# Attention with a mixture of experts on one core: the experts' lower clip and product in one VectorE instruction

## Chip, core and metric

The kernel runs on one core of a Trainium2 chip. The metric is the time of one execution on the device in microseconds (us). PE is the TensorE matmul engine, PEld its weight loads, DVE is VectorE, ACT is ScalarE, POOL is GpSimd, SP is SyncE, which here issues the transfers.

## What is computed

Eight batches of 512 rows of 128 values, float32 throughout:

```python
xn = layernorm(x)                              # x: (8, 512, 128)
s  = attention(xn)                             # 16 heads of 8, rope on Q and K, causal softmax, W_O
t  = xn * rsqrt(mean(xn * xn) + 1e-5) * norm_scale
logits = t @ gate_w + gate_b                   # 8 experts
top_v, top_i = top_k(logits, 2); probs = softmax(top_v)
# of each expert, weighted by probs for the rows that chose it:
h  = t @ w1 + b1                               # 128 -> 512
x_glu = minimum(h[..., ::2], 7.0)
x_lin = clip(h[..., 1::2], -7.0, 7.0)
hid   = x_glu * sigmoid(1.702 * x_glu) * (x_lin + 1.0)
y  = hid @ w2 + b2                             # 256 -> 128
out = x + s * silu(xn + sum of the two weighted y)
```

## The kernel before

Each engine runs one program, written by hand, and they meet at semaphores. `timeline()` (L71) lays out when a piece of work is issued: iteration `i` has 40 steps `k`, and for every step there is a list of named events. Every engine walks through all steps in the same order (`steps()`, L193) and issues its part of each event, so the order on every engine is fixed by this table and by the branch for the event's name. An engine never passes over an instruction that waits.

**Attention.** Batch b uses iteration b. In each step PE computes one piece of the transposed scores (L953) for batch i and, at the step's end, one piece of the plain scores (L982) for batch i + 1. Of the latter DVE takes the row maxima (`row_maxima`, L786 to L797), also at the end of its step; PE may run two steps ahead of them, since there are two S banks (the wait on `max_done`, L976). ACT takes exponentials of the former (L600); POOL zeroes the masked triangle in most batches (event "sel", L522); PE multiplies by the values (L1020). Keys and queries of the batch after next are projected (L1049), rotated on DVE (L850) and cut into three bf16 parts by `cut()` (L345 to L355, on POOL but for batch 2, with two casts on ACT), which go out to DRAM and back through SP's queue.

**Experts.** Routing sorts the rows by expert into 72 slots of 128 rows (`NF`). The scatter through POOL (L550) ends at about 155 us, and then slots run in iterations 1 to 5, 15 to an iteration, beside the attention. Slot n begins at step `k = (n % 15) * 40 // 15`:

- SP loads its rows `xs` five steps earlier (L449), ACT copies its expert's weights to `chosen` (L661), PE transposes the rows (event "F", L1085) and ACT copies them out (L668);
- k + 2 and k + 3: PE computes the gated and then the linear half of h into one bank (L1092, L1028);
- k + 3 (event "H2"): DVE reads both halves out of the bank. `glu` = min(h + bias, 7) in two instructions of 128x128 (L857), `lin` in two more (L861). `lin` is clipped there before its bias is added, to limits from which the bias has been taken off: two columns per half of the weights, `LIN_LO` and `LIN_HI`;
- k + 4: ACT takes tanh of `glu` (L673);
- k + 4 (event "lift"): POOL adds bias + 1 (`LIN_B`) to `lin`, two instructions of 128x128 (L538), and multiplies it by `glu`, one of 128x256 (L542), in place;
- k + 6 (event "glu"): DVE makes `hid` = (tanh + 1) * `lin` (L871), in place, after waits for `tanh_done` and `prod_done`; the factor 0.5 of the sigmoid is in the weights;
- k + 8, in the "F" of slot n + 3: PE multiplies `hid` by the second weights (L1080), ACT copies the result out, SP writes it to `y_d`.

When all slots are done POOL gathers the results by row (L564), and the mixing with the attention's output on DVE and ACT ends the kernel. The event "bias" (L831) makes the columns `LIN_LO`, `LIN_HI` and `LIN_B` once, in iteration 0.

Of the kernel before, what the change touches and what calls it, by code (L numbers as in the profile page):

```python
# [11 lines left out]
ALU = mybir.AluOpType  # L12
# [4 lines left out]
P = 128  # L17
# [9 lines left out]
LIMIT, ALPHA, EPS, THETA = 7.0, 1.702, 1e-5, 10000.0  # L27
# [15 lines left out]
LIFT_AT = 4  # L43
# [7 lines left out]
W1_AT, W2_AT, B2_AT, B1_AT = 0, 2 * I, 2 * I + 2 * D, 2 * I + 2 * D + D // 2  # L51
W_COLS = B1_AT + 8
GLU_B, LIN_LO, LIN_HI, LIN_B = (B1_AT + 2 * n for n in range(4))
# [6 lines left out]
XBUF, FBUF, HBUF, WBUF = 5, 3, LAG, LAG + 1  # L60
# [10 lines left out]
def timeline():  # L71
# [5 lines left out]
    at = {i: [[] for _ in range(STEPS)] for i in range(-2, B + 2)}  # L77

    def put(i, k, name, which):
        at[i + k // STEPS][k % STEPS].append((name, which))  # L80
# [4 lines left out]
    for b in range(B):  # L85

        i = b - 2
# [48 lines left out]
    for n in range(NF + LAG):  # L136
        i, k = 1 + n // SLOTS, (n % SLOTS) * STEPS // SLOTS
        if n < NF:
            put(i, k - XLOAD_AHEAD, "xload", n)
            put(i, k - 1, "wcopy", n)  # L140
            put(i, k + H_AT, "H", n)
            first(i, k + H_AT + 1, "H2", n)
            put(i, k + TANH_AT, "tanh", n)
            put(i, k + LIFT_AT, "lift", n)
            put(i, k + GLU_AT, "glu", n)
        put(i, k, "F", n)
        if n >= LAG:
            put(i, k + 1, "yout", n)
# [58 lines left out]
def build(nc, x_h, wq_h, wv_h, wo_h, cos_h, sin_h, scale_h, gate_w_h, gate_b_h, w1_h, b1_h, w2_h, b2_h, out_h):  # L207
    ctx = ExitStack()
    with ctx:
# [3 lines left out]
        def sem(name):  # L213
            return ctx.enter_context(nc.semaphore(name))
# [74 lines left out]
        def dram(name, shape, dt=F32):  # L289
# [35 lines left out]
        slot_copied, halves_read, tanh_done, prod_done, hid_done, lin_biased = (sem(n) for n in (  # L325
            "slot_copied", "halves_read", "tanh_done", "prod_done", "hid_done", "lin_biased"))
# [148 lines left out]
        def _(pool):  # L475
# [37 lines left out]
            for i, k, events in steps():  # L513
                for name, a in events:
# [18 lines left out]
                    elif name == "lift":  # L533

                        pool.wait_ge(halves_read, 2 * (a + 1))
                        for c in range(2):
                            at = slice(P * c, P * (c + 1))
                            nc.gpsimd.tensor_scalar(lin[:, a % HBUF, at], lin[:, a % HBUF, at],  # L538
                                                    chosen[:, a % WBUF, LIN_B + c:LIN_B + c + 1], None,
                                                    ALU.add).then_inc(lin_biased, 1)  # L540
                        pool.wait_ge(lin_biased, 2 * (a + 1))
                        nc.gpsimd.tensor_tensor(lin[:, a % HBUF, :], lin[:, a % HBUF, :], glu[:, a % HBUF, :],  # L542
                                                ALU.mult).then_inc(prod_done, 1)
# [136 lines left out]
        def _(dve):  # L680
            n_r = [0]

            def link(ins):

                n_r[0] += 1
                ins.then_inc(r_dve, 1)
                dve.wait_ge(r_dve, n_r[0])
# [111 lines left out]
            for i, k, events in steps():  # L799
                for name, a in events:  # L800
# [30 lines left out]
                    elif name == "bias":  # L831

                        lin_b = b1[:, :, 2:4]
                        v.tensor_scalar(weights[:, :, LIN_HI:LIN_HI + 2], lin_b, -1.0, LIMIT, ALU.mult, ALU.add)
                        link(v.tensor_scalar(weights[:, :, LIN_B:LIN_B + 2], lin_b, 1.0, None, ALU.add))
                        link(v.tensor_scalar(weights[:, :, LIN_LO:LIN_LO + 2], lin_b, -1.0, -LIMIT, ALU.mult, ALU.add))

# [13 lines left out]
                    elif name == "H2":  # L851
# [8 lines left out]
                        for c in range(2):  # L860
                            ins = v.tensor_scalar(lin[:, a % HBUF, P * c:P * (c + 1)], src[:, I + P * c:I + P * (c + 1)],  # L861
                                                  w[:, LIN_LO + c:LIN_LO + c + 1], w[:, LIN_HI + c:LIN_HI + c + 1],
                                                  ALU.max, ALU.min)
                        ins.then_inc(halves_read, 1)
                    elif name in ("sum", "rest", "low") and a in CUT_BY_DVE:
                        cut(nc.vector, dve, name, a)
                    elif name == "glu":
# [287 lines left out]
```

## Time and profile before

| | |
|---|---|
| Time, median of 3 runs | 591.52 us (587.86 to 595.41) |
| The profiled execution | 590.32 us, of which the span of instructions is 588.5 us |
| Mean granted TensorE clock of the profiled execution | 0.925 |
| Largest groups on DVE | row maxima L795, 240.4 us busy, and their accumulator reads 73.0 us |
| Largest group on ACT | exponentials L600, 188.6 us |
| Largest groups on PE | plain scores L982, 133.1 us; transposed scores L953, 104.3 us |

Busy time counts an engine's instructions while they run; an idle time is put down to the engine whose signal ended it. Instructions on one engine overlap a little, so the sum of the durations is above the busy time. The chain is the work that ended last, followed back from the last instruction. The rows on which the prediction rests have a section of their own below.

### The profile page before, as it was taken

What the parts mean: (1) busy time and instruction counts of PE and PEld (TensorE: products, weight loads), DVE (VectorE), ACT (ScalarE), POOL (GpSimd) and SP (SyncE); (2) the same over time, 40 slices, a digit from 0 to 9 for tenths busy, and PEclk for the clock granted to TensorE, in tenths of its full rate; (3) what the DMA queues carried; (4) which work ended last, traced back from release to release, by engine and by line L of the source; (5) the groups of instructions that cost most, each with busy time, mean ns of one, the idle gap of its engine ahead of it and who ended that gap; (6) DMA issues with size and microseconds to landing.
All of it is one profiled execution on the core that took longest, in us unless ns stands there. A gap on an engine that the chain in (4) does not pass through costs nothing.

```text
span 588.5 us, 11831 instructions
## 1 busy us (share of the span) xinstructions
PE 472.5 (80%) x3638; PEld 300.8 (51%) x3690; DVE 481.4 (82%) x1775; ACT 353.0 (60%) x679; POOL 390.0 (66%) x511
## 2 busy tenths in 40 slices
PE   0390765977499999989999989989999987877874
PEld 0280211433275666666676666666676654333532
DVE  7938897788587989889897979889897986897563
ACT  0236010564475877686876867686876865555862
POOL 9341387777456967597666867597666867777750
PEclk9985755889799999999999999999999999998997
DMA  9957927316221334206321444206331435454562
GB/s 275 343 196 144 229 90 157 111 52 177 75 74 37 110 92 92 64 25 164 70 74 38 112 85 90 64 26 164 72 72 37 113 90 139 119 163 127 149 172 72
DMA packets 71817, 67.02 MB, mean 114 GB/s; under 512 B 9499, under 2 KB 63387, under 8 KB 69659
## 3 DMA queue, kind: packets, MB, share of 16 engines
q1 hardware_dynamic: 67659, 57.87, 37.4%
q0 software_dynamic: 4096, 8.40, 5.0%
q8 instruction: 30, 0.49, 0.4%
q14 instruction: 32, 0.26, 0.2%
HBM read 37.78 MB, written 28.45 MB: 113 GB/s over the span
## 4 chain that ended last, share of the span: by engine, by line
PE 30%; DVE 28%; POOL 18%; issue 12%; DMA 7%; SPq 2%; ACT 2%; ACTq 0%; DVEq 0%; POOLq 0%
POOL sorted_d L550 11%; DVE bank L795 9%; PE bank L1020 7%; DVE lin L861 4%; PE bank L982 4%; PE bank L1049 4%; PE bank L1092 3%; PE bank L953 3%; PE bank L1080 3%; DVE glu L857 2%; DMA xs<-sorted_d 2%; DVE rowmax L795 2%; DMA xall<-xn_d 2%; PE bank L1070 2%; PE bank L1028 2%
## 5 line engine op out<-in xcount | busy, mean ns | idle before, releaser
L795 DVE CUSTOM_DVE_ANT_0 bank<-bank,mask 128x512 f32<-128x512 f32 (+3 forms) x512 | 240.4, 515 | 41.3 <-PE bank L982 39.8
L600 ACT ACTIVATE probs<-bank 128x512 f32<-128x512 f32 x320 | 188.6, 603 | 96.5 <-PE bank L963 64.1
L982 PE MATMUL bank<-ks,qs 96*128 96x512 bf16 (+3 forms) x512 | 133.1, 323 | 43.6 <-DVE rowmax L795 28.4
L538 POOL TENSOR_SCALAR lin<-lin,xall 128x128 f32<-128x128 f32 x144 | 90.7, 640 | 82.2 <-DVE lin L861 82.2
L953 PE MATMUL bank<-qs,ks 128*128 128x384 bf16 (+3 forms) x460 | 104.3, 297 | 3.6 <-ACT probs L600 2.0
L982 PEld LDWEIGHTS bank<-ks,qs 96*128 96x128 bf16 x512 | 45.7, 102 | 95.9 <-DVE rowmax L795 61.2
L1020 PE MATMUL bank<-probs,vs 128*16 128x512 f32 (+3 forms) x1024 | 84.3, 449 | 2.0 <-ACT probs L600 0.7
L550 POOL DMA_INDIRECT sorted_d<-xall,index x64 | 62.8, 981 | 19.1 <-issue 19.1
L795 DVE DVE_READ_ACCUMULATOR2_ANT rowmax<- 128x1 f32 x512 | 73.0, 143 | 0.0
L661 ACT COPY xall<-weights 128x840 f32 x72 | 64.2, 892 | 7.6 <-DMA sorted_d<-xall,index 6.1
L953 PEld LDWEIGHTS bank<-qs,ks 128*128 128x128 bf16 x512 | 47.7, 99 | 35.0 <-issue 4.7
L522 POOL TENSOR_SCALAR_AFFINE_SELECT probs<-probs 128x384 f32<-128x384 f32 (+1 forms) x120 | 56.0, 498 | 9.5 <-ACT probs L600 9.5
L564 POOL DMA_INDIRECT xall<-y_d,index x48 | 47.6, 993 | 15.1 <-issue 14.2
L542 POOL TENSOR_TENSOR lin<-lin,glu 128x256 f32<-128x256 f32 x72 | 52.5, 730 | 6.0
L1092 PE MATMUL bank<-slot,xall 128*128 128x128 f32 x288 | 47.0, 286 | 9.5 <-issue 4.9
L861 DVE TENSOR_SCALAR lin<-bank,xall 128x128 f32<-128x128 f32 x144 | 52.0, 404 | 0.0
L668 ACT COPY slot<-bank 128x256 f32<-128x256 f32 (+1 forms) x75 | 27.6, 368 | 40.6 <-PE bank L1085 37.5
L1092 PEld LDWEIGHTS bank<-slot,xall 128*128 128x128 f32 x288 | 39.3, 190 | 21.4 <-issue 12.2
L1020 PEld LDWEIGHTS bank<-probs,vs 128*16 128x16 f32 x1024 | 23.8, 97 | 49.7 <-issue 44.7
L1080 PE MATMUL bank<-xall,lin 128*128 128x128 f32 x288 | 45.8, 282 | 0.7
L1028 PE MATMUL bank<-slot,xall 128*128 128x128 f32 x288 | 43.6, 274 | 0.8
L857 DVE TENSOR_SCALAR glu<-bank,xall 128x128 f32<-128x128 f32 x144 | 43.7, 346 | 0.0
(157 smaller groups left out, 718.3 us busy)
## 6 DMA issues: line engine op xcount, KB each, us to landing
parts_d<-parts SPq DMA_DIRECT2D x8, 768.0 KB
ks<-parts_d SPq DMA_DIRECT2D x96, 64.0 KB
sorted_d<-probs SPq DMA_DIRECT2D x4, 1152.0 KB, 8.6
xs<-sorted_d SPq DMA_DIRECT2D x72, 64.0 KB, 2.2
y_d<-slot SPq DMA_DIRECT2D x72, 64.0 KB, 1.5
xall<-in_x SPq DMA_DIRECT2D x16, 256.0 KB, 4.6
xp<-xnT_d SPq DMA_DIRECT2D x14, 256.0 KB, 4.7
qs<-parts_d SPq DMA_DIRECT2D x16, 192.0 KB
```

What stands on the lines that cost most here:

```text
L522: nc.gpsimd.affine_select(out=blk, in_=blk, compare_op=ALU.is_ge, fill=0.0, base=0, pattern=[[0, blk.shape[1]], [1, P]], channel_multiplie ...
L538: nc.gpsimd.tensor_scalar(lin[:, a % HBUF, at], lin[:, a % HBUF, at], chosen[:, a % WBUF, LIN_B + c:LIN_B + c + 1], None, ALU.add).then_in ...
L550: nc.gpsimd.indirect_dma_start(out=sorted_d, out_offset=bass.IndirectOffsetOnAxis(ap=index[:, s, t:t + 1], axis=0), in_=xall[:, t, :], in_ ...
L600: nc.scalar.activation(dst, src, ACT.Exp, scale=float(DH) ** -0.5).then_inc(exp_done, 1)
L661: nc.scalar.copy(chosen[:, a % WBUF, :], src).then_inc(weights_chosen, 1)
L795: ins = v.tensor_tensor_reduce(out=scores, in0=scores, in1=mask[:, S - w:S], scale=1.0, scalar=LEAST, op0=ALU.add, op1=ALU.max, accum_out= ...
L861: ins = v.tensor_scalar(lin[:, a % HBUF, P * c:P * (c + 1)], src[:, I + P * c:I + P * (c + 1)], w[:, LIN_LO + c:LIN_LO + c + 1], w[:, LIN_ ...
L953: ins = nc.tensor.matmul(out[:, col:col + w], ks[par][:, h, P * kt:P * (kt + 1)], qs[par][:, h, P * kt:S], start=(n == 0 or not by_pe), st ...
L982: ins = nc.tensor.matmul(out[:, col:col + w], qs[par][0:MROW, h, P * qt:P * (qt + 1)], ks[par][0:MROW, h, 0:w], start=True, stop=True, ski ...
L1020: ins = nc.tensor.matmul(bank[32 * c:32 * c + VC, PV_BANK, P * kt:S], vs[:, kt, HG * g + c, :], probs[:, g % 2, c, PT_AT[kt]:PT_AT[kt] + w ...
L1080: nc.tensor.matmul(dst[:, Y_AT], hid[:, a % HBUF, P * c:P * (c + 1)], w[:, W2_AT + D * c:W2_AT + D * (c + 1)], start=(c == 0), stop=False)
L1092: nc.tensor.matmul(dst[:, P * c:P * (c + 1)], w[:, P * c:P * (c + 1)], slot[:, a % FBUF, X_AT], start=True, stop=True)
```

## The change

The event "lift" and its three POOL instructions are gone. The linear half is now first given its bias + 1 and its upper limit, 8.0, in the two DVE instructions that read it from the bank; these take one pointer scalar and an immediate where they had two pointer scalars. A new event "prod" at k + 5 has one DVE instruction of 128x256 that takes the maximum with -6.0 and multiplies by `glu`. `tanh`, "glu" and all else stand where they did. The columns `LIN_LO` and `LIN_HI` are no longer made or copied, so the weights of an expert have 836 columns instead of 840. In the changed file the row maxima are at L784, the read of `glu` at L843, that of `lin` at L847, the product at L855 and `hid` at L861.

```diff
--- before.py
+++ after.py
@@ -40,7 +40,7 @@
 UNITS = 5
 H_AT = 2
 TANH_AT = 4
-LIFT_AT = 4
+LIFT_AT = 5
 GLU_AT = 6
 IN_6 = 4
 SPACING = 9
@@ -49,8 +49,8 @@
 
 
 W1_AT, W2_AT, B2_AT, B1_AT = 0, 2 * I, 2 * I + 2 * D, 2 * I + 2 * D + D // 2
-W_COLS = B1_AT + 8
-GLU_B, LIN_LO, LIN_HI, LIN_B = (B1_AT + 2 * n for n in range(4))
+W_COLS = B1_AT + 4
+GLU_B, LIN_B = (B1_AT + 2 * n for n in range(2))
 
 
 NF = (B * S * 2) // P + E
@@ -141,7 +141,7 @@
             put(i, k + H_AT, "H", n)
             first(i, k + H_AT + 1, "H2", n)
             put(i, k + TANH_AT, "tanh", n)
-            put(i, k + LIFT_AT, "lift", n)
+            put(i, k + LIFT_AT, "prod", n)
             put(i, k + GLU_AT, "glu", n)
         put(i, k, "F", n)
         if n >= LAG:
@@ -322,8 +322,8 @@
             "mT_copied", "v_copied", "aT_copied", "s_copied", "s_out"))
         xs_in = [sem(f"xs_in{n}") for n in range(XBUF)]
         y_out = [sem(f"y_out{n}") for n in range(FBUF)]
-        slot_copied, halves_read, tanh_done, prod_done, hid_done, lin_biased = (sem(n) for n in (
-            "slot_copied", "halves_read", "tanh_done", "prod_done", "hid_done", "lin_biased"))
+        slot_copied, halves_read, tanh_done, prod_done, hid_done = (sem(n) for n in (
+            "slot_copied", "halves_read", "tanh_done", "prod_done", "hid_done"))
         c_in, s_in, mix_step, mix_tanh, out_done = (sem(n) for n in ("c_in", "s_in", "mix_step", "mix_tanh", "out_done"))
         gathered = [sem(f"gathered{n}") for n in range(YBUF)]
 
@@ -530,17 +530,6 @@
                         nc.gpsimd.memset(weights[:, :, B2_AT:B1_AT], 0.0).then_inc(stacks_made[1], 1)
                         pool.wait_ge(stacks_made[1], 4)
                         nc.gpsimd.memset(vs[:, :, :, DH:DH + 1], 1.0).then_inc(stacks_made[1], 1)
-                    elif name == "lift":
-
-                        pool.wait_ge(halves_read, 2 * (a + 1))
-                        for c in range(2):
-                            at = slice(P * c, P * (c + 1))
-                            nc.gpsimd.tensor_scalar(lin[:, a % HBUF, at], lin[:, a % HBUF, at],
-                                                    chosen[:, a % WBUF, LIN_B + c:LIN_B + c + 1], None,
-                                                    ALU.add).then_inc(lin_biased, 1)
-                        pool.wait_ge(lin_biased, 2 * (a + 1))
-                        nc.gpsimd.tensor_tensor(lin[:, a % HBUF, :], lin[:, a % HBUF, :], glu[:, a % HBUF, :],
-                                                ALU.mult).then_inc(prod_done, 1)
                     elif name == "scatter":
                         if a == 0:
                             pool.wait_ge(routed, 1)
@@ -831,10 +820,7 @@
                     elif name == "bias":
 
                         lin_b = b1[:, :, 2:4]
-                        v.tensor_scalar(weights[:, :, LIN_HI:LIN_HI + 2], lin_b, -1.0, LIMIT, ALU.mult, ALU.add)
                         link(v.tensor_scalar(weights[:, :, LIN_B:LIN_B + 2], lin_b, 1.0, None, ALU.add))
-                        link(v.tensor_scalar(weights[:, :, LIN_LO:LIN_LO + 2], lin_b, -1.0, -LIMIT, ALU.mult, ALU.add))
-
                         link(v.tensor_scalar(b2_raw[:, :], b2_raw[:, :], 2.0, None, ALU.mult))
                         link(v.tensor_copy(b2_parts[:, 0, :], b2_raw[:, :]))
                         link(v.tensor_tensor(b2_raw[:, :], b2_raw[:, :], b2_parts[:, 0, :], ALU.subtract))
@@ -859,11 +845,15 @@
                         ins.then_inc(halves_read, 1)
                         for c in range(2):
                             ins = v.tensor_scalar(lin[:, a % HBUF, P * c:P * (c + 1)], src[:, I + P * c:I + P * (c + 1)],
-                                                  w[:, LIN_LO + c:LIN_LO + c + 1], w[:, LIN_HI + c:LIN_HI + c + 1],
-                                                  ALU.max, ALU.min)
+                                                  w[:, LIN_B + c:LIN_B + c + 1], 1.0 + LIMIT, ALU.add, ALU.min)
                         ins.then_inc(halves_read, 1)
                     elif name in ("sum", "rest", "low") and a in CUT_BY_DVE:
                         cut(nc.vector, dve, name, a)
+                    elif name == "prod":
+
+                        dve.wait_ge(halves_read, 2 * (a + 1))
+                        v.scalar_tensor_tensor(lin[:, a % HBUF, :], lin[:, a % HBUF, :], 1.0 - LIMIT, glu[:, a % HBUF, :],
+                                               ALU.max, ALU.mult).then_inc(prod_done, 1)
                     elif name == "glu":
 
                         dve.wait_ge(tanh_done, a + 1)
```

DVE's order about the end of slot 39, in iteration 3, before. L857 and L861 are the reads of slot 40, L795 the row maxima and L871 makes `hid` of slot 39:

```order
887 L857 TENSOR_SCALAR glu<-bank,xall 128x128 x2
888 L861 TENSOR_SCALAR lin<-bank,xall 128x128 x2
889 L795 ISA bank,rowmax<-bank,mask 128x256
890 L795 ISA rowmax 128x1
891 L795 ISA bank,rowmax<-bank,mask 128x256
892 L795 ISA rowmax 128x1
893 L871 SCALAR_TENSOR_TENSOR lin<-tanh_g,lin 128x256
894 L795 ISA bank,rowmax<-bank,mask 128x512
895 L795 ISA rowmax 128x1
896 L795 ISA bank,rowmax<-bank,mask 128x384
```

The same place now; here L843 and L847 read slot 40, L855 is the new product, first of slot 39 and at the end of slot 40, and L861 makes `hid` of slot 39:

```order
924 L843 TENSOR_SCALAR glu<-bank,xall 128x128 x2
925 L847 TENSOR_SCALAR lin<-bank,xall 128x128 x2
926 L855 SCALAR_TENSOR_TENSOR lin<-lin,glu 128x256
927 L784 ISA bank,rowmax<-bank,mask 128x256
928 L784 ISA rowmax 128x1
929 L784 ISA bank,rowmax<-bank,mask 128x256
930 L784 ISA rowmax 128x1
931 L861 SCALAR_TENSOR_TENSOR lin<-tanh_g,lin 128x256
932 L784 ISA bank,rowmax<-bank,mask 128x512
933 L784 ISA rowmax 128x1
934 L855 SCALAR_TENSOR_TENSOR lin<-lin,glu 128x256
```

The product came in behind the reads of the next slot, five rows ahead of the `hid` of its own slot, and the next product one row maximum after that.

POOL's order in iteration 1, before. L522 are the selects of "sel", L538 and L542 are "lift", L349, L352 and L355 the three parts of the cut:

```order
52 L522 AFFINE_SELECT probs<-probs 128x3x128 x2
53 L522 AFFINE_SELECT probs<-probs 128x2x128
54 L349 TENSOR_TENSOR qk<-qk,qk_sin 128x1024
55 L538 TENSOR_SCALAR lin<-lin,xall 128x128 x2
56 L542 TENSOR_TENSOR lin<-lin,glu 128x256
57 L352 TENSOR_TENSOR qk<-qk,parts 128x1024
58 L522 AFFINE_SELECT probs<-probs 128x3x128 x2
59 L522 AFFINE_SELECT probs<-probs 128x2x128
60 L538 TENSOR_SCALAR lin<-lin,xall 128x128 x2
61 L542 TENSOR_TENSOR lin<-lin,glu 128x256
62 L355 TENSOR_TENSOR parts<-qk,parts 128x2x512
63 L538 TENSOR_SCALAR lin<-lin,xall 128x128 x2
```

The same place now:

```order
42 L522 AFFINE_SELECT probs<-probs 128x3x128 x2
43 L522 AFFINE_SELECT probs<-probs 128x2x128
44 L349 TENSOR_TENSOR qk<-qk,qk_sin 128x1024
45 L352 TENSOR_TENSOR qk<-qk,parts 128x1024
46 L522 AFFINE_SELECT probs<-probs 128x3x128 x2
47 L522 AFFINE_SELECT probs<-probs 128x2x128
48 L355 TENSOR_TENSOR parts<-qk,parts 128x2x512
```

Between the selects and the parts of the cut nothing of the slots is left; their order among themselves is the same.

## Rows read from the trace of the kernel before

**Rows 1.** Page, part 1: engine, busy us, share of the span, instructions (x).
```profile
PE 472.5 (80%) x3638; PEld 300.8 (51%) x3690; DVE 481.4 (82%) x1775; ACT 353.0 (60%) x679; POOL 390.0 (66%) x511
```

**Rows 2.** Chain that ended last, whole span: start us, us, what.
```profile
369.43 0.72 DVE lin L861 x2
...
434.88 0.72 DVE lin L861 x2
```

**Rows 3.** Stretches: from:to, length, busy (instructions) of PE, PEld, DVE, ACT, POOL; clock, DMA.
```profile
388.00:454.00 66.00, 61.90 (x512) 44.20 (x521) 58.69 (x228) 50.26 (x98) 47.61 (x74) 1.00 0.35 81
```

**Rows 4.** The chain from 388 to 454 us: shares by line, then pieces: start, us, what.
```profile
by line: DVE bank L795 17.4%; PE bank L1020 10.9%; DVE lin L861 8.9%; PE bank L982 7.5%; PE bank L1092 7.4%; issue 6.9%; PE bank L1080 6.7%; PE bank L1049 5.8%; DVE glu L857 4.8%; PE bank L953 4.3%; PE bank L1028 4.3%; DVE rowmax L795 3.2%;
...
402.05 0.57 DVE bank L795
...
408.17 0.39 PE bank L982 x2
...
415.07 0.43 DVE bank L795
...
424.91 0.38 PE bank L1057 x4
...
436.24 0.63 PE bank L1066 x4
```

**Rows 5.** DVE in four stretches: length, busy (instructions), clock, DMA share, GB/s.
```profile
396.78:402.05 5.27, 5.07 (x19) 1.00 0.64 202
408.17:415.07 6.90, 4.61 (x18) 1.00 0.32 81
424.91:429.98 5.07, 4.84 (x19) 1.00 0.57 92
436.24:453.79 17.55, 14.00 (x51) 1.00 0.15 40
```

**Rows 6.** Groups: line, engine, operation, out<-in, count | busy us, mean ns | idle before <-releaser.
```profile
L538 POOL TENSOR_SCALAR lin<-lin,xall 128x128 f32<-128x128 f32 x144 | 90.7, 640 | 82.2 <-DVE lin L861 82.2
...
L542 POOL TENSOR_TENSOR lin<-lin,glu 128x256 f32<-128x256 f32 x72 | 52.5, 730 | 6.0
L861 DVE TENSOR_SCALAR lin<-bank,xall 128x128 f32<-128x128 f32 x144 | 52.0, 404 | 0.0
...
L857 DVE TENSOR_SCALAR glu<-bank,xall 128x128 f32<-128x128 f32 x144 | 43.7, 346 | 0.0
...
L871 DVE SCALAR_TENSOR_TENSOR lin<-tanh_g,lin 128x256 f32<-128x256 f32 x72 | 33.1, 459 | 0.2 <-issue 0.2
```

**Rows 7.** The xs transposes L1085: what the engine sat idle for (us, times).
```profile
  DMA xs<-sorted_d: 3.9, 5
```

**Rows 8.** L871 over the whole span: duration ns, min/median/max.
```profile
L871 DVE SCALAR_TENSOR_TENSOR lin<-tanh_g,lin x72: 415/420/764, 169.4 to 480.3; 128x256 f32<-128x256 f32 x72
```

**Rows 9.** DVE in order of time: start us, us, engine, line, operation.
```profile
418.66 0.61 DVE L857 TENSOR_SCALAR glu<-bank,xall 128x128 f32<-128x128 f32 x2
419.18 0.73 DVE L861 TENSOR_SCALAR lin<-bank,xall 128x128 f32<-128x128 f32 x2
419.82 0.70 DVE L795 CUSTOM_DVE_ANT_0 bank<-bank,mask 128x512 f32<-128x512 f32 x1
...
420.93 0.42 DVE L871 SCALAR_TENSOR_TENSOR lin<-tanh_g,lin 128x256 f32<-128x256 f32 x1
421.26 0.56 DVE L795 CUSTOM_DVE_ANT_0 bank<-bank,mask 128x384 f32<-128x384 f32 x1
```

**Rows 10.** POOL and DVE about 396.6 us, in order of time.
```profile
394.92 2.13 POOL L355 TENSOR_TENSOR parts<-qk,parts 128x1024 bf16<-128x1024 f32 x1
...
396.57 0.75 DVE L871 SCALAR_TENSOR_TENSOR lin<-tanh_g,lin 128x256 f32<-128x256 f32 x1
```

## Prediction

> **What bounds the kernel now.** The page comes first [rows 1]: DVE is busy for 481.4 us and PE for 472.5 us of 588.5, about the same, POOL for 390.0 us. The totals decide nothing. The change touches the slots of the experts, which lie between about 158 and 485 us, and that part is periodic: the same piece of the chain, the clip of one slot, stands at 369.43 and at 434.88 us, one iteration of 65.45 us apart [rows 2]. In a stretch of 66.00 us PE is busy for 61.90, DVE for 58.69 and POOL for 47.61 us, at a granted TensorE clock of 1.00, the 2.4 GHz level [rows 3]. PE has 4.1 us to spare, DVE 7.3 us, POOL 18.4 us.
>
> Two engines as full as this are told apart by the chain of work. In that iteration it changes sides [rows 4]: it lies on DVE from 402.05 to 408.17 us and from 415.07 to 424.91, and on PE from 408.17, from 424.91 and from 436.24 on. Read over the whole iteration, PE holds it in the four stretches of [rows 5], 34.8 us, and for 2.1 us at the ends, and DVE for the other 29.1 us. Where PE holds it, DVE's gaps are found: 0.20 us of 5.27, 2.29 of 6.90, 0.23 of 5.07 and 3.55 of 17.55, together 6.3 of its 7.3 us. In the code the coupling is the pair of S banks: PE may be two steps ahead of the row maxima and no more.
>
> POOL bounds nothing here. It waited 82.2 us for DVE's clipped half, and the consumer of its product, L871, was never held by it: 0.2 us of idle time ahead of 72 of them, and that from another cause [rows 6].
>
> **The change, part by part.**
>
> *The three POOL instructions.* 144 with 90.7 us and 72 with 52.5 us [rows 6], 143.2 us of POOL's busy time, go. As nobody on the chain waited for the product, their direct worth is nothing. Indirectly they stand ahead of POOL's part in cutting the next batch's keys and queries, and the transfers behind that cut share SP's queue with the xs loads. PE's waits for xs loads are 3.9 us in 5 cases in the whole span [rows 7]. This is the most that an earlier POOL can give back, and nothing the least. I take 1 us, since an iteration that gets longer for another reason hides such a wait too.
>
> *The new product on DVE.* It is a scalar_tensor_tensor of 128x256 f32 from two SBUF tiles, as L871 is: same operation, shape, type and memories. L871 has a median of 420 ns and a maximum of 764 [rows 8], a mean of 459 [rows 6]. What it takes from DVE is less, as instructions overlap: one starts at 420.93 and the next at 421.26, so 0.33 us [rows 9]. The mean is 39 ns over the median because of a few long ones that lie beside POOL's work, as the 0.75 us at 396.57, which began under POOL's L355 [rows 10]. The selects and cuts on POOL stay, so the new product meets them too, and I add 0.04 us. Here the Trainium skill, "GPSIMD Engine Reference", Specifications, agrees with the row: it says that GpSimd contends for its SBUF interfaces with DVE instructions that have two SBUF inputs.
>
> *The clip.* Before, L861 takes two pointer scalars; now it takes one and an immediate, which is L857's form exactly (one PSUM source of 128x128, ADD then MIN). L857 has a mean of 346 ns, L861 404 [rows 6]; the pair of L857 takes 0.52 us to the next start (418.66 to 419.18) and the pair of L861 0.64 (419.18 to 419.82) [rows 9]. So I expect 0.12 us less a slot; the bounds are 0 and 0.12.
>
> *The order.* DVE's product stands a step ahead of L871. In 43 of 72 cases it comes right behind a row maximum, in 19 behind the clip pair of the next slot, never behind its own, and three or more rows ahead of the L871 that needs it. Its wait is for work of its own engine that ended long before, and no wait is added. Behind it in the queue stand the row maxima, for which PE waits, so what reaches PE is its length and nothing more. ScalarE's weight copy has 836 columns instead of 840 and "bias" has two small instructions less; neither is on the chain: nothing.
>
> *The sum.* Per slot DVE gets 0.33 + 0.04 - 0.12 = 0.25 us more, for 72 slots 18.0 us. An iteration has 15 slots, so DVE's 58.69 us become about 62.4 of 66: it would fit if every gap were of use. The clip L861 holds 8.9% of the chain of that iteration [rows 4], 5.9 us, which at 0.64 us a pair is nine of the 15 slots. I take it that the products of these nine fall into DVE's stretches too. They count in full: 9 x 0.25 = 2.25 us. The other six fall into PE's stretches, where they add 1.5 us against gaps of 6.3 us, and I count them at nothing; if that cover were gone they would cost those 1.5 us. 72 slots are 4.8 iterations: 4.8 x 2.25 = 10.8 us. Less 1 us from POOL it is +9.8. The profiled execution took 590.3 us (span 588.5 and 1.8 around it), so it would take 600.1; the median of the three runs is 1.2 us above that execution, and I say 601.
>
> *A rule that speaks against this change.* The rows show a row maximum of 512 columns at 0.70 us and one of 384 at 0.56 [rows 9]: 0.14 us for 128 columns, 0.28 for 256. L871 with 256 columns takes 0.42, so it too goes at about one column after the other. The Trainium skill, "Vector Engine (DVE) Microarchitecture Reference", Points that are easy to get wrong, states that a scalar_tensor_tensor with two non-bf16 SBUF sources has half the throughput. By that the product would take 0.28 us more than L871 does. The trace speaks against it, as L871 is itself such an instruction.
>
> **The rivals.**
>
> *DVE becomes the only bound (slower by more).* If the clip stays at 0.64 us (the second pointer was not what made it longer), a slot costs 0.37 us. If PE's stretches don't absorb their six slots, because a delay is handed on through the two S banks, all slots count. The first alone gives 4.8 x 9 x 0.37 = 16.0 us, or 606; the second alone 18.0, or 608; both 72 x 0.37 = 26.6, or 617. A product at half the pace would add 43 x 0.28 = 12 us to my sum, or 613; its share in this case is small, 0.03. For it: two of PE's stretches have gaps of only 0.20 and 0.23 us. Against: the other two have 5.8 us. It decides from the point where an iteration gains over 3 us.
>
> *Room in the gaps and a better release (faster).* If the product goes wholly into DVE's gaps (15 x 0.37 = 5.6 of 7.3 us), what is left is the shorter clip, 4.8 x 9 x 0.12 = 5.2 us, and the xs waits, 3.9 us: 590.3 - 9.1 = 581. It decides if DVE's stretches of the chain have hidden room. [rows 9] speak against that: there each instruction begins before its forerunner's record ends. It would be faster, yet by 1.5% only.
>
> *The change pays for itself.* The clip and the xs waits against nine products an iteration, 16.0 - 5.2 - 3.9 = +6.9 us, or 598: no case of its own, it lies in my range.
>
> **How the numbers follow.** My forecast has 0.55, around 601, itself between 596 and 606. The first rival has 0.30 (606 to 617, most of it below 612), the faster one 0.12 (581 to 590), and 0.03 is left for what I don't see. The range that leaves 2 in 10 out is 590 to 612. About 2% (12 us) is what a measurement of this kernel can tell from no change; from 591.5, slower by over 2% is above 603.3. That takes nearly all of the first rival and a fifth of the forecast: 0.39. Faster by over 2%, below 579.7, is beyond even the second rival: 0.05. The same: 0.56.
>
> **What would show it.** In the profile of the changed kernel: POOL busy for about 247 us; the product near 0.42 us in the median and 0.33 from start to start; the second clip near 346 ns (if it is 404, that term is wrong); DVE busy for about 62.4 us in 66; an iteration of about 67.7 us where it had 65.45; DVE's gaps in PE's stretches smaller, but there. Above 68.5 us the six slots were not absorbed. At 65.5 or below DVE's stretches had room, and the forecast is wrong in its main step. If the granted clock in the slots falls from 1.00, something else has happened.

## The result, and the profile after

The changed kernel takes 616.4 us (613.95 to 618.37) against 591.9 us: slower by 3.8%, ratio 1.038 [1.034, 1.043], 24.5 us more. The forecast was 601 us with a range from 590 to 612, so the time lies above it. Page part 1 of the changed kernel, to set against [rows 1]:

```profile
PE 478.2 (78%) x3638; PEld 303.5 (49%) x3690; DVE 512.6 (84%) x1845; ACT 356.3 (58%) x679; POOL 250.6 (41%) x295
```

POOL is busy for 250.6 us, as forecast (247). DVE has 512.6 us, 31.2 more, where the sum had 18.0. The stretches of two iterations, from the start of one batch's first rotation on DVE (L836) to that of the next; columns as in [rows 3]:

```profile
319.98:390.08 70.10, 62.01 (x512) 44.16 (x518) 64.52 (x240) 50.37 (x96) 17.89 (x27) 1.00 0.30 76
390.08:460.79 70.71, 62.94 (x511) 44.80 (x518) 64.58 (x240) 50.38 (x96) 18.33 (x27) 0.98 0.31 75
```

An iteration takes 70.1 to 71.8 us, 70.7 in the mean of four, where in the kernel before the same four take 65.8 in the mean (65.3 to 66.6). One of those before:

```profile
242.11:307.98 65.87, 61.65 (x511) 44.05 (x518) 58.10 (x225) 49.66 (x96) 47.33 (x72) 1.00 0.33 81
```

DVE is busy for 64.5 us of an iteration where it was for 58.1. 4.8 iterations times 4.9 us is 23.4 us, so nearly all of the loss lies in the slots. In the second of the two iterations above the granted clock is 0.98, not 1.00.

The groups on DVE and POOL, columns as in [rows 6]:

```profile
L843 DVE TENSOR_SCALAR glu<-bank,xall 128x128 f32<-128x128 f32 x144 | 43.6, 345 | 0.8 <-PE bank L1018 0.8
L847 DVE TENSOR_SCALAR lin<-bank,xall 128x128 f32<-128x128 f32 x144 | 43.2, 342 | 0.0
L861 DVE SCALAR_TENSOR_TENSOR lin<-tanh_g,lin 128x256 f32<-128x256 f32 x72 | 42.8, 594 | 0.0
...
L855 DVE SCALAR_TENSOR_TENSOR lin<-lin,glu 128x256 f32<-128x256 f32 x72 | 37.7, 524 | 0.0
...
L355 POOL TENSOR_TENSOR parts<-qk,parts 128x1024 bf16<-128x1024 f32 x7 | 15.3, 2181 | 1.2 <-ACT parts L621 1.2
```

The second clip L847 went from 404 ns to 342, the size of its twin L843: that term came as forecast. But the product L855 has a mean of 524 ns, not 460, and `hid`, which the change leaves alone, went from 459 to 594 (L871 before, L861 now). Both still have a median of 418 to 420 ns, so a few long ones make the mean. Here they are, with what POOL and PE did, in order of time (start us, us, engine, line):

```profile
399.94 2.47 POOL L349 TENSOR_TENSOR qk<-qk,qk_sin 128x1024 f32<-128x1024 f32 x1 [1.02 <-DVE qk_sin L836]
...
400.83 1.86 DVE L855 SCALAR_TENSOR_TENSOR lin<-lin,glu 128x256 f32<-128x256 f32 x1
...
403.56 2.13 POOL L352 TENSOR_TENSOR qk<-qk,parts 128x1024 f32<-128x1024 f32 x1 [1.16 <-ACT parts L618]
...
404.26 1.71 DVE L861 SCALAR_TENSOR_TENSOR lin<-tanh_g,lin 128x256 f32<-128x256 f32 x1
...
409.45 2.13 POOL L355 TENSOR_TENSOR parts<-qk,parts 128x1024 bf16<-128x1024 f32 x1
...
409.85 2.01 DVE L861 SCALAR_TENSOR_TENSOR lin<-tanh_g,lin 128x256 f32<-128x256 f32 x1
...
411.78 0.42 DVE L784 CUSTOM_DVE_ANT_0 bank<-bank,mask 128x256 f32<-128x256 f32 x1
...
412.01 1.19 PE L1070 MATMUL bank<-xall,lin 128*128 128x128 f32 x4 [1.86 <-DVE lin L861]
```

The first product takes 1.86 us, the two `hid` 1.71 and 2.01. Each began while POOL was inside one of its three 128x1024 instructions of the cut, and each ended 0.28 us after that instruction did: L349 ended at 402.41 and the product at 402.69, L352 at 405.69 and `hid` at 405.97, L355 at 411.58 and `hid` at 411.86. [rows 10] show such a meeting of the kernel before. It ended in the same way, 0.27 us after L355, but as it began late the wait was short. The kernel before has five of them, all with L355 and each with 0.47 or 0.48 us of it left. The changed kernel has thirteen, five of the product and eight of `hid`, with 1.43 to 1.73 us left. In the chain (start, us, what) the third of them and PE's wait for it stand one behind the other:

```profile
409.42 0.52 DVE lin L847 x2
409.93 1.94 DVE lin L861
411.87 0.14 issue
412.01 1.19 PE bank L1070 x4
```

The same stall recurs with the iterations. Counted as (mean - 0.42 us) x 72 over the product and `hid`, stalls were 2.8 us in the kernel before and are 7.5 + 12.5 = 20.0 us now. Of these the thirteen meetings with the cut make 18.4 us and meetings with the selects L522 the rest. PE's waits grew with them; the first line is from the kernel before, the others from the changed one:

```profile
PE bank L982 <- DVE rowmax L795: 28.4, 54, 3.7
...
PE bank L972 <- DVE rowmax L784: 43.7, 75, 3.9
...
PE bank L1070 <- DVE lin L861: 10.7, 8, 1.9
```

The waits for the row maxima grew from 28.4 to 43.7 us; the wait of L1070 is new. In this iteration the clock falls too. The last column but two is the granted clock; PE is busy for 2.79 of 5 us between 408 and 413, and then the clock is down at 0.77 although PE is full again. The first line shows the same place of the iteration before:

```profile
338.00:343.00 5.00, 2.78 (x20) 2.09 (x20) 4.92 (x16) 3.37 (x6) 3.44 (x4) 1.00 0.14 39
...
397.00:403.00 6.00, 4.89 (x40) 3.00 (x33) 4.67 (x13) 3.83 (x7) 3.82 (x4) 1.00 0.08 22
403.00:408.00 5.00, 3.57 (x28) 2.95 (x29) 4.97 (x16) 3.79 (x9) 2.13 (x1) 1.00 0.04 13
408.00:413.00 5.00, 2.79 (x18) 2.25 (x17) 4.93 (x16) 3.25 (x6) 3.45 (x4) 0.89 0.14 39
413.00:418.00 5.00, 4.64 (x40) 2.82 (x39) 4.90 (x19) 2.70 (x6) 0.00 (x0) 0.77 0.03 8
418.00:424.00 6.00, 5.77 (x52) 4.02 (x52) 5.26 (x24) 4.60 (x10) 1.53 (x3) 1.00 0.80 221
```

Between 413 and 418 PE thus ran in part at the 1.2 GHz level. The clock fell in two of the four iterations read (means of 0.95 and 0.98), where the kernel before had 1.00 in all four. But an iteration earlier PE was busy for just as little, 2.78 of 5 us, and the clock stayed at 1.00. So these rows do not show that the idle time brought it down.

### The profile page after: what moved, and what is told of

The parts are those of the page before. It is cut to its first block, busy times and chain, and to the rows that moved or that the text cites. A ratio compares the mean times of both kernels' runs of the same rounds, so it can differ in the third digit from the quotient of the medians.

```text
span 613.4 us, 11685 instructions
## 1 busy us (share of the span) xinstructions
PE 478.2 (78%) x3638; PEld 303.5 (49%) x3690; DVE 512.6 (84%) x1845; ACT 356.3 (58%) x679; POOL 250.6 (41%) x295
## 4 chain that ended last, share of the span: by engine, by line
PE 35%; DVE 28%; POOL 14%; issue 13%; DMA 5%; ACT 3%; SPq 1%; ACTq 0%; DVEq 0%; POOLq 0%
POOL sorted_d L539 10%; PE bank L1010 9%; DVE bank L784 8%; PE bank L972 5%; PE bank L1070 4%; PE bank L1039 4%; PE bank L943 3%; DVE lin L861 3%; PE bank L1082 3%; PE bank L1018 3%; DVE lin L855 3%; DVE lin L847 2%; DVE glu L843 2%; DVE rowmax L784 2%; PE bank L1060 2%
## 5 line engine op out<-in xcount | busy, mean ns | idle before, releaser
L784 DVE CUSTOM_DVE_ANT_0 bank<-bank,mask 128x512 f32<-128x512 f32 (+3 forms) x512 | 241.1, 513 | 36.2 <-PE bank L972 34.3
L972 PE MATMUL bank<-ks,qs 96*128 96x512 bf16 (+3 forms) x512 | 134.0, 325 | 58.8 <-DVE rowmax L784 43.7
L522 POOL TENSOR_SCALAR_AFFINE_SELECT probs<-probs 128x384 f32<-128x384 f32 (+1 forms) x120 | 56.3, 500 | 252.9 <-ACT probs L589 252.9
L784 DVE DVE_READ_ACCUMULATOR2_ANT rowmax<- 128x1 f32 x512 | 72.6, 142 | 0.0
L650 ACT COPY xall<-weights 128x836 f32 x72 | 64.2, 892 | 8.5 <-DMA sorted_d<-xall,index 6.6
L1070 PE MATMUL bank<-xall,lin 128*128 128x128 f32 x288 | 47.7, 290 | 11.0 <-DVE lin L861 10.7
L1082 PE MATMUL bank<-slot,xall 128*128 128x128 f32 x288 | 47.4, 288 | 2.1 <-DVE lin L847 1.6
L1070 PEld LDWEIGHTS bank<-xall,lin 128*128 128x128 f32 x288 | 39.4, 196 | 19.4 <-issue 19.0
L1082 PEld LDWEIGHTS bank<-slot,xall 128*128 128x128 f32 x288 | 40.1, 192 | 13.0 <-issue 6.2
L1018 PE MATMUL bank<-slot,xall 128*128 128x128 f32 x288 | 44.8, 279 | 0.8
L843 DVE TENSOR_SCALAR glu<-bank,xall 128x128 f32<-128x128 f32 x144 | 43.6, 345 | 0.8 <-PE bank L1018 0.8
L1018 PEld LDWEIGHTS bank<-slot,xall 128*128 128x128 f32 x288 | 42.7, 196 | 1.2
L847 DVE TENSOR_SCALAR lin<-bank,xall 128x128 f32<-128x128 f32 x144 | 43.2, 342 | 0.0
```

What stands on the lines that cost most here:

```text
L522: nc.gpsimd.affine_select(out=blk, in_=blk, compare_op=ALU.is_ge, fill=0.0, base=0, pattern=[[0, blk.shape[1]], [1, P]], channel_multiplie ...
L650: nc.scalar.copy(chosen[:, a % WBUF, :], src).then_inc(weights_chosen, 1)
L784: ins = v.tensor_tensor_reduce(out=scores, in0=scores, in1=mask[:, S - w:S], scale=1.0, scalar=LEAST, op0=ALU.add, op1=ALU.max, accum_out= ...
L843: ins = v.tensor_scalar(glu[:, a % HBUF, P * c:P * (c + 1)], src[:, P * c:P * (c + 1)], w[:, GLU_B + c:GLU_B + c + 1], LIMIT, ALU.add, ALU ...
L972: ins = nc.tensor.matmul(out[:, col:col + w], qs[par][0:MROW, h, P * qt:P * (qt + 1)], ks[par][0:MROW, h, 0:w], start=True, stop=True, ski ...
L1018: ins = nc.tensor.matmul(dst[:, P * c:P * (c + 1)], w[:, P * c:P * (c + 1)], slot[:, a % FBUF, X_AT], start=True, stop=True)
```

## Experiments

The theories. **A**: an instruction on DVE with two SBUF inputs, meeting a POOL instruction with two inputs, waits for its end; the stalls make up the excess over the forecast. (On POOL's side this form turned out too narrow: experiment 6.) **B**: the stalls lie beside other work, and what was wrong is that all fifteen slots of an iteration count. The kernel before ran beside each group of runs at 593.0 to 593.5 us.

**1. The cut left out, in both kernels.** POOL's instructions stay, on 8 of 1024 columns.

```diff
-                engine.tensor_tensor(qk[:, :, :], qk[:, :, :], qk_sin[:, :, :], ALU.add).then_inc(qk_sum, 1)
+                n = 4 if b >= 3 else S
+                engine.tensor_tensor(qk[:, :, 0:n], qk[:, :, 0:n], qk_sin[:, :, 0:n], ALU.add).then_inc(qk_sum, 1)
...
```

> Kernel before, with POOL's three parts of the cut for batches 3 to 7 done on 8 of 1024 columns (the rest is left out), all waits kept. Theory A (DVE's two-input instructions wait for a two-input POOL instruction that is running, 1.3 to 1.6 us each time): little changes, the five L871 that took 0.75 us go back to 0.42 and the xs waits of 3.9 us mostly go, so 586 to 590 us. Theory B (the excess over the forecast is that all 15 slots of an iteration count, and POOL's cut has no part in it): the same here; the run is the base for the next one.

> Changed kernel, with POOL's three parts of the cut for batches 3 to 7 done on 8 of 1024 columns (the rest is left out). Theory A: the product and hid are back at means of 0.42 to 0.46 us, and the difference to the same cut-down kernel before is the forecast's 10 us, so 597 to 601 us. Theory B: the difference to it stays at about 24 us, so 611 to 614 us.

Measured: 589.9 us from the kernel before (ratio 0.993 [0.988, 0.998]) and 593.8 from the changed one (1.001 [0.996, 1.006]). One iteration of each, the kernel before first:

```profile
244.14:308.89 64.75, 61.45 (x511) 44.07 (x518) 57.61 (x225) 49.53 (x96) 41.56 (x72) 1.00 0.33 82
```

```profile
247.38:313.16 65.78, 61.67 (x512) 44.06 (x518) 60.20 (x239) 49.66 (x96) 12.14 (x27) 1.00 0.33 81
```

`hid` and the product of the changed one:

```profile
L864 DVE SCALAR_TENSOR_TENSOR lin<-tanh_g,lin 128x256 f32<-128x256 f32 x72 | 31.3, 435 | 0.0
L858 DVE SCALAR_TENSOR_TENSOR lin<-lin,glu 128x256 f32<-128x256 f32 x72 | 30.4, 422 | 0.0
```

The same POOL work costs the kernel before 3.2 us and the changed one 22.6. Without it the change costs 4.0 us. B expected 24 and falls. A's direction holds, but its own number was 10, and 593.8 us lies below its range of 597 to 601: the product costs less by itself than the forecast said. DVE got 2.6 us busier per iteration (57.6 to 60.2) and the iteration 1.0 us longer.

**2. A second product.** To see how much of DVE's work counts where the cut is out of the way, one more product was put on DVE at k + 4 of the changed kernel with the cut left out; its result is not used.

```diff
+            put(i, k + 4, "extra", n)
...
+                        v.scalar_tensor_tensor(spare[:, :], cos[:, 0:I], 1.0 - LIMIT, sin[:, 0:I],
+                                               ALU.max, ALU.mult).then_inc(extra_done, 1)
```

> The changed kernel with the cut left out (nocut_after, 593.8 us), with one more scalar_tensor_tensor of 128x256 f32 on DVE per slot at k + 4; its result is not used. It adds 0.33 us a slot, 4.95 us an iteration, where DVE is busy for 60.2 of 65.7 us. If the share of DVE's work that counts is the forecast's nine slots of fifteen, +14 us, or 608. If the first product's 4 us (22% of its 72 x 0.25) are the rule, +5 us, or 599. If the first product used up the room and all of the second counts, +24 us, or 617.

Measured: 610.2 us (1.029 [1.023, 1.035]), 16.4 more than with one.

```profile
250.43:319.14 68.71, 61.99 (x510) 43.82 (x518) 64.36 (x254) 50.31 (x96) 12.16 (x27) 1.00 0.31 77
```

An iteration takes 68.7 us, 2.9 more, for 4.2 us more of busy time. So 0.4 of the first product's work counted and 0.7 of the second's. None of the three expectations was met; the forecast's share, at 608, came nearest. The likely reading is that the gaps took in most of the first, and what they had taken was not there for the next; the second also stands at another place, k + 4.

**3. One more product on the kernel before.** The same instruction in the kernel before at k + 5, with POOL's three instructions in place.

> Kernel before, POOL's product kept, with one more scalar_tensor_tensor of 128x256 f32 from two SBUF tiles on DVE per slot, where the changed kernel has its product; its result is not used. It loads DVE by 0.12 us a slot more than the change did, since the clip keeps two pointers. Theory A in its form that the product's removal from POOL is what put the cut beside DVE's instructions: stalls stay few, nine slots of fifteen count, 4.8 x 9 x 0.37 = 16 us, so 605 to 611 us. Theory B: above the changed kernel, 616 + 8 = 622 to 626 us.

Measured: 624.5 us (1.051 [1.047, 1.056]). The time is in B's range, but the trace shows A's cause:

```profile
L872 DVE SCALAR_TENSOR_TENSOR spare<-cos,sin 128x256 f32<-128x256 f32 x72 | 51.7, 719 | 0.0
...
L878 DVE SCALAR_TENSOR_TENSOR lin<-tanh_g,lin 128x256 f32<-128x256 f32 x72 | 31.0, 430 | 0.0
```

The added instruction has a mean of 719 ns for a median of 420, 21.5 us of stalls, and it meets POOL's cut, its selects and its product. Two rows of it:

```profile
208.46 0.73 POOL L545 TENSOR_TENSOR lin<-lin,glu 128x256 f32<-128x256 f32 x1
...
208.62 0.85 DVE L872 SCALAR_TENSOR_TENSOR spare<-cos,sin 128x256 f32<-128x256 f32 x1
```

POOL's two-input L545 ends at 209.19 and DVE's instruction, begun 0.16 us after it, at 209.47: 0.28 us again. A's range, 605 to 611 us, is missed by over 13. What falls is the form of A in which stalls come from taking the lift off POOL. A further two-input instruction on DVE brings them by itself, and here it was the added one that met POOL while `hid` had a mean of 430.

**4. The cut in pieces.** The changed kernel with each part of the cut on POOL in eight instructions.

```diff
+            w = S // 8 if b >= 3 else S
+            return [slice(c, c + w) for c in range(0, S, w)]
...
+                for q in pieces(b):
+                    ins = engine.tensor_tensor(qk[:, :, q], qk[:, :, q], qk_sin[:, :, q], ALU.add)
+                ins.then_inc(qk_sum, 1)
...
```

> Changed kernel, nothing left out, with each POOL part of the cut for batches 3 to 7 issued as eight instructions of 128x128 in place of one of 128x1024. Theory A: a DVE instruction waits for the piece that is running at most, under 0.5 us, so 10 to 14 of the 17 us of stalls go: 601 to 607 us. Theory B: POOL has time to spare and nothing moves, 616 us within 2.

Measured: 610.1 us (1.028 [1.023, 1.032]). The stalls went, from 20.0 to 2.8 us, as A expected, but the time fell by 6.3 only, to 3 us above A's range (601 to 607) and 4 below B's (614 to 618):

```profile
L872 DVE SCALAR_TENSOR_TENSOR lin<-tanh_g,lin 128x256 f32<-128x256 f32 x72 | 33.0, 458 | 0.0
...
L866 DVE SCALAR_TENSOR_TENSOR lin<-lin,glu 128x256 f32<-128x256 f32 x72 | 30.3, 421 | 0.0
...
L360 POOL TENSOR_TENSOR qk<-qk,parts 128x128 f32<-128x128 f32 x40 | 16.7, 451 | 5.8 <-ACT parts L629 5.8
```

Eight pieces of 451 ns are 3.6 us for a part that took 2.13. ScalarE has a cast between the parts and waits for it in its queue, with all that it does for the slots behind that; the releaser in brackets:

```profile
263.61 1.04 ACT L629 CAST parts<-qk 128x1024 bf16<-128x1024 f32 x1 [1.75 <-POOL qk L355]
```

**5. The pieces, with the casts later.** The same with ScalarE's casts and POOL's later parts one to three steps later in the order, and once with four pieces a part.

```diff
-        for name, k in (("sum", 4), ("hi", 5), ("rest", 7), ("mid", 8), ("low", 10)):
+        at_k = (4, 7, 7, 10, 10) if b >= 3 else (4, 5, 7, 8, 10)
...
-        put(i, 24 if b == 1 else q0 + 11, "parts", b)
+        put(i, 24 if b == 1 else q0 + (13 if b >= 3 else 11), "parts", b)
```

> As split8_after, with the five steps of the cut of batches 3 to 7 spread out: ScalarE's two casts and POOL's later parts stand one to three steps later in the order, so that ScalarE no longer waits in its queue for POOL's slower pieces (1.75 us before one cast in split8_after). Theory A (stalls of DVE's two-input instructions beside the cut, and what is left in split8_after is ScalarE's wait): 595 to 601 us, near the changed kernel with the cut left out (593.8). Theory B (the rest of split8_after's excess is DVE's own load): no gain, 608 to 612 us.

> As split8_late with four pieces of 256 columns a part: less time on POOL, longer stalls at a collision (up to 0.7 us). Theory A: within 2 us of split8_late. Theory B: 608 to 612 us too.

Measured: 604.6 us (1.020 [1.013, 1.026]) with eight pieces and 601.6 (1.015 [1.008, 1.022]) with four, stalls of 5 us in both. So 12 to 15 us of the 616.4 come back with nothing left out of the computation, by this alone. With eight pieces it is 3.6 us over A's range (595 to 601) and as far below B's (608 to 612), and the two times differ by 2.9 where A allowed 2. Both are above the 593.8 us without the cut, and this rest is not explained in full. One of the four iterations read with eight pieces (71.5 us against 67.1) holds a wait for an xs load of 2.7 us.

**6. One input on POOL.** The three parts as instructions with one input, over the same elements.

```diff
+                 engine.tensor_scalar(qk[:, :, :], qk[:, :, :], 1.0, None, ALU.mult)).then_inc(qk_sum, 1)
...
```

> Changed kernel with POOL's three parts of the cut for batches 3 to 7 as tensor_scalar instructions of the same 128x1024 elements with one input, in place of tensor_tensor with two (the second operand is left out). POOL stays busy beside the slots for a like time. Theory A1 (a DVE instruction with two SBUF inputs waits for a POOL instruction with two inputs, as L871 ran in 0.42 us beside POOL's one-input L538): no instruction over 1 us among L855 and L861, 594 to 600 us. Theory A2 (it waits for any long POOL instruction): stalls of 1.3 to 1.6 us stay, 611 to 618 us.

Measured: 600.5 us (1.015 [1.007, 1.023]), stalls of 3.4 us. The product beside such an instruction:

```profile
391.43 2.88 POOL L350 TENSOR_SCALAR qk<-qk 128x1024 f32<-128x1024 f32 x1 [1.01 <-DVE qk_sin L839]
...
392.31 0.53 DVE L858 SCALAR_TENSOR_TENSOR lin<-lin,glu 128x256 f32<-128x256 f32 x1
```

POOL is inside it for 2.88 us, longer than any part of the cut, and the product that begins 0.88 us later takes 0.53 us. So DVE does not wait to the end just because POOL is busy; which instruction POOL runs decides. A second input on POOL's side is not the condition, though. The selects have one input, as these had, and in the same run they hold `hid`:

```profile
399.04 0.52 POOL L525 TENSOR_SCALAR_AFFINE_SELECT probs<-probs 128x384 f32<-128x384 f32 x1
...
399.09 0.75 DVE L864 SCALAR_TENSOR_TENSOR lin<-tanh_g,lin 128x256 f32<-128x256 f32 x1
```

The select ends at 399.56 us and `hid` at 399.84, 0.28 us later, as behind the cut. Through all the traces it is so: tensor_tensor and affine_select on POOL hold the two-SBUF-input instruction to their end, tensor_scalar does not. What sets tensor_scalar apart was not found. The time is at the upper edge of A1's range (594 to 600) and 10 us below A2's. The 6.7 us above the run without the cut have a wait of 0.76 us of ScalarE's cast for the longer part in them.

**7. The cut on DVE.**

```diff
-CUT_BY_DVE = (2,)
+CUT_BY_DVE = (2, 3, 4, 5, 6, 7)
```

> Changed kernel with the cut of batches 3 to 7 moved from POOL to DVE, as it is for batch 2: three instructions of 1.2 us more per iteration on the fuller engine, 17 to 18 us of DVE work in all, and no two-input POOL instruction left beside the slots. Theory A: the 17 us of stalls go and the same amount of work comes, 611 to 618 us. Theory B (stalls had no part): 616 plus the most of 17 us, 626 to 634 us.

Measured: 612.1 us (1.033 [1.026, 1.041]), stalls of 3.0 us. DVE got 18 us of work and the kernel is 4 us faster for it. That only 3 of 20 us of stalls are left and the time is within A's range speaks for A; B's is missed by 14.

**8. The product's place.** At k + 4 in place of k + 5.

```diff
-LIFT_AT = 5
+LIFT_AT = 4
```

> Changed kernel with the event prod one step earlier, at k + 4, where lift stood: the place alone is undone. Theory A: which of DVE's instructions meet the cut changes, so the time follows the sum of stalls in its trace (17 us over the kernel before in the changed one), between 600 us with none and 618. Theory B (the length of DVE's work counts, not the place): 616 us within 3.

Measured: 615.6 us (1.037 [1.029, 1.045]), with 20.7 us of stalls, now 12 on the product and 9 on `hid`. It lies in the range of either theory and does not tell A from B: the stalls moved from one instruction to the other, their sum stayed, and so did the time.

**9. The product out of PSUM, straight behind the clip.**

```diff
-                            ins = v.tensor_scalar(lin[:, a % HBUF, P * c:P * (c + 1)], src[:, I + P * c:I + P * (c + 1)],
-                                                  w[:, LIN_B + c:LIN_B + c + 1], 1.0 + LIMIT, ALU.add, ALU.min)
+                            v.tensor_scalar(src[:, at], src[:, at], w[:, LIN_B + c:LIN_B + c + 1], 1.0 + LIMIT,
+                                            ALU.add, ALU.min).then_inc(clipped, 1)
...
+                        v.scalar_tensor_tensor(lin[:, a % HBUF, :], src[:, I:2 * I], 1.0 - LIMIT, glu[:, a % HBUF, :],
+                                               ALU.max, ALU.mult).then_inc(halves_read, 1)
```

> Changed kernel with the clipped linear half kept in its PSUM bank and the product taken straight behind it from PSUM and glu, so that it has one SBUF input; hid (L861) keeps two. The bank is free 0.4 to 0.5 us later a slot. Theory A (two SBUF inputs are what waits): the product has no instruction over 0.5 us even beside the cut, L861 keeps its long ones, 606 to 614 us. Theory A' (any DVE instruction with two tensor inputs waits, wherever they lie): the product has long ones too, 614 to 622 us.

Measured: 619.9 us (1.046 [1.038, 1.055]). No product was ever long:

```profile
L851 DVE SCALAR_TENSOR_TENSOR lin<-bank,glu x72: 423/425/426, 170.2 to 503.4; 128x256 f32<-128x256 f32 x72
```

From its new place it never met the cut. But in ten cases it began inside a select, and it did not wait for it, while `hid`, with two SBUF inputs, did. One place shows both:

```profile
340.70 0.52 POOL L521 TENSOR_SCALAR_AFFINE_SELECT probs<-probs 128x384 f32<-128x384 f32 x1
...
340.94 0.42 DVE L851 SCALAR_TENSOR_TENSOR lin<-bank,glu 128x256 f32<-128x256 f32 x1
...
341.17 0.41 POOL L521 TENSOR_SCALAR_AFFINE_SELECT probs<-probs 128x256 f32<-128x256 f32 x1
341.28 0.58 DVE L859 SCALAR_TENSOR_TENSOR lin<-tanh_g,lin 128x256 f32<-128x256 f32 x1
```

The product ends 0.14 us behind its select, `hid` 0.28 us behind the next one. So one input in PSUM in place of SBUF takes the wait away, as far as the selects show it. A's other expectation failed: `hid` did not keep its long instructions, its mean was 443 ns. The stalls are gone, 2 us are left, and yet the time is the longest of the versions that compute just what is asked. It lies in the range of A' (614 to 622) and missed A's (606 to 614), both for another reason: the bank is read to the end only by the product, and PE waits for it, where it waited 4.2 us for the clip in the kernel before:

```profile
PE bank L1080 <- DVE lin L851: 15.8, 19, 1.0
```

**10. The clip alone.** The kernel before with the new clip; POOL takes the maximum where it added the bias.

```diff
-                                                  w[:, LIN_LO + c:LIN_LO + c + 1], w[:, LIN_HI + c:LIN_HI + c + 1],
-                                                  ALU.max, ALU.min)
+                                                  w[:, LIN_B + c:LIN_B + c + 1], 1.0 + LIMIT, ALU.add, ALU.min)
```

> Kernel before with the new clip alone: DVE's second pair with one pointer scalar and an immediate, POOL keeps three instructions (the lower limit against an immediate where it added the bias, then the product). It measures the term of the shorter clip: 0.12 us a slot, nine slots of fifteen on the chain, 5 us, so 585 to 588 us against 592; if the clip lies beside other work, 590 to 592.

Measured: 590.7 us (0.997 [0.993, 1.001]), a difference that the interval does not separate from none.

```profile
L860 DVE TENSOR_SCALAR lin<-bank,xall 128x128 f32<-128x128 f32 x144 | 43.2, 342 | 0.0
```

The instruction is shorter by the forecast's 60 ns. The kernel is 2.6 us shorter in the median, not the 5 us of the expectation that counted nine slots (585 to 588 us); the time is in the other range, 590 to 592, for a clip beside other work. `hid` (L869) had a mean of 486 ns here, 2 us more of stalls than in the kernel before, so part of the gain may have been eaten by these. No version that computes everything beat the kernel before by more than its interval.

## Why the prediction was wrong

- **The state before** was read rightly. PE and DVE alternate, and POOL's product was waited for by nobody.
- **The clip** (0.12 us a slot less) came true: 342 ns for 404. **The product's own length**, 0.42 us as L871's, too: its median is 420, and two SBUF sources do not halve its rate: with one of them in PSUM (experiment 9) it took 425 ns, no less. The Trainium skill's "Vector Engine (DVE) Microarchitecture Reference", Points that are easy to get wrong, would have had it at an estimated 0.70 us; the trace does not agree.
- **The term that failed is the 0.04 us for meetings with POOL.** It was taken from L871's mean, 39 ns over its median, as though each instruction met POOL as often as L871 had. In the changed kernel it is 0.104 us on the product and 0.174 on `hid`, which had been left out of the sum altogether. DVE's instruction waits for what POOL has still to do, up to 1.73 us here, and the place decides that. L871 had met the cut five times with 0.47 us of it left and missed another part by little: L352 ended at 391.50 us in one iteration and L871 began at 391.80. Over the run stalls rose by 17.2 us. With the cut's work left out of both kernels, 4.0 of the 24.5 us are left. With it as tensor_scalar instructions about 8 are, and with it in pieces and the casts moved 8 to 11 (these two against the kernel before that ran beside them).
- **That the selects and cuts on POOL stay** held for their order, not for their times. With three instructions a slot gone, L352 starts 13.48 us into an iteration where it started at 14.80, and L355 in three of the four iterations at 19.38 where it started at 20.35. `hid`'s own stalls went from 2.8 to 12.5 us in the changed kernel, but kept to 0.7 us in experiment 3, where POOL's work had stayed. That points to both halves of the change as bringing stalls, each in its own instruction; POOL's three instructions alone were not taken away.
- **Nine slots of fifteen in full (10.8 us)** was over-sized: without the cut the change costs 4.0 us. The share read from the chain came near for a second product (16.4 us against 14) and not for the first. The two misses went in opposite directions, and the stalls were by far the larger.
- **The first rival** names a time, 617, that is the one measured, for causes that did not occur: the clip did get shorter, and the slots in PE's stretches were absorbed. As a mechanism it failed. The prediction's own sign for it, an iteration above 68.5 us, came (70.7) and would have misled: it was said to show that the six slots were not absorbed, but without the cut's work the iteration took 65.8 us with the same product in it. That POOL contends with DVE's two-SBUF-input instructions stood in the prediction, from the Trainium skill, "GPSIMD Engine Reference", Specifications. The traces agree with it for POOL's tensor_tensor and affine_select. Beside tensor_scalar they show next to nothing of it, 0.53 us in place of 0.42 beside one of 2.88 us. What the prediction did not have is that DVE's instruction waits until POOL's has finished, at whatever length that has.
- **POOL's release** (1 us for the xs loads): PE's waits for them went from 3.9 to 3.3 us, about as said. The clock, named as a sign of something else, fell in two of four iterations; its part of the loss was not separated.

## What to carry to other kernels

When work moves from GpSimd to VectorE, compare not only durations. List the long tensor_tensor and affine_select instructions that stay on GpSimd and the instructions on VectorE with two SBUF inputs, and price a meeting at the rest of the GpSimd instruction. Where a mean lies over its median in the old trace, look up what the long ones met, and how late, before using it as a price. Where they must run together, shorter GpSimd instructions returned about half of the loss here (12 to 15 us), once what waits for their end was given the time.

## What the runs showed of the hardware

- A DVE scalar_tensor_tensor with two SBUF inputs that began inside a POOL tensor_tensor ended 0.27 to 0.29 us after the end of that one: behind instructions of 0.73 us (experiment 3) as behind those of 2.13 and 2.47. Only where so little of POOL's was left that its own 0.42 us covered it was there no wait.
- The same holds behind POOL's affine_select, which has one input: `hid` ended 0.28 us after a select of 0.52 us (experiment 6). With one input in PSUM it took 0.42 us inside such selects (experiment 9).
- Beside a POOL tensor_scalar of 2.88 us it took 0.53 us, beside L538 in the kernel before 0.42, and in experiment 3 at most 0.56.
- The row maxima, with one input in PSUM and one in SBUF, kept their 702 ns for 512 columns in the changed kernel, beside the same cut.
- Cut in eight, a POOL tensor_tensor of 128x1024 (2.13 us) takes 3.6 us, 0.45 a piece; in four, about 2.9, 0.72 a piece.
- A second pointer scalar where an immediate would do costs DVE 60 ns in an instruction of 128x128 from PSUM (404 against 342).
